# Hybrid attention and FFN kernel: router coefficients spread by DMA in float32, routing and stage edges moved further ahead

**Trace summary.** The page is one execution under the profiler, slowest core; times in us unless marked ns, Lnnn a source line. Parts: engine busy times, 40 slices in busy tenths (PEclk is TensorE's granted clock), DMA queues, the critical chain, the costliest instruction groups (busy, mean ns, idle before and its releaser), DMA issues.

```text
span 1654.5 us, 40671 instructions
## 1 busy us (share of the span) xinstructions
PE 1555.5 (94%) x14759; PEld 943.5 (57%) x14759; DVE 1216.7 (74%) x4249; ACT 903.5 (55%) x1459; POOL 361.2 (22%) x532
## 2 busy tenths in 40 slices
PE   2898999999999998999999899999999996999999
PEld 0344444444444443666665677777777775666665
DVE  1888889899989994777777456565656656777775
ACT  1376777677777766444443455555555552444443
POOL 3244445444445434000001000000000001000000
PEclk9699999999999999999999999999999998999999
DMA  4655544544444420000000000000000000000000
GB/s 81 116 76 89 78 63 69 68 68 71 75 62 63 70 47 2 1 0 0 0 0 1 2 2 2 2 2 2 2 2 2 3 2 2 1 26 0 25 25 26
DMA packets 59972, 50.97 MB, mean 31 GB/s; under 512 B 8108, under 2 KB 58268, under 8 KB 59804
## 3 DMA queue, kind: packets, MB, share of 16 engines
q1 hardware_dynamic: 57332, 47.06, 17.9%
q10 hardware_dynamic: 2472, 1.67, 0.6%
HBM read 5.87 MB, written 4.19 MB: 6 GB/s over the span
## 4 chain that ended last, share of the span: by engine, by line
PE 74%; DMA 6%; DVE 5%; SPq 5%; ACT 4%; issue 3%; POOL 1%; ACTq 0%; DVEq 0%; POOLq 0%
PE f_ps_out L1184 9%; PE l_ps_attn L1582 8%; PE f_ps_gate L1198 8%; PE f_ps_up L1201 8%; PE ps_pv L763 6%; PE ps_max L699 5%; PE l_ps_feat L1607 4%; PE ps_exp L725 4%; PE l_ps_pv L1621 4%; DMA q_stack<-max_rows 3%; DMA k_stack<-parts 3%; SPq L395 2%; SPq L369 2%; DVE probs L585 2%; PE l_ps_feat L1600 2%
## 5 line engine op out<-in xcount | busy, mean ns | idle before, releaser
L585 DVE CUSTOM_DVE_ANT_0 probs<-ps_max,mask_neg 128x512 bf16<-128x512 f32 (+3 forms) x1024 | 449.0, 483 | 75.7 <-PE ps_max L699 75.4
L501 ACT ACTIVATE probs<-ps_exp 128x512 f32<-128x512 f32 x640 | 349.5, 602 | 154.7 <-PE ps_exp L725 143.7
L699 PE MATMUL ps_max<-k_stack,q_stack 72*128 72x512 bf16 (+3 forms) x1024 | 256.5, 314 | 32.1 <-DMA k_stack<-parts 16.7
L1459 DVE TENSOR_TENSOR l_attn<-l_ps_attn,causal 128x1024 f32<-128x1024 f32 x128 | 156.8, 1225 | 168.6 <-PE l_ps_attn L1582 168.6
L725 PE MATMUL ps_exp<-q_stack,k_stack 75*128 75x512 bf16 (+3 forms) x1024 | 247.4, 305 | 13.3 <-DMA q_stack<-max_rows 9.9
L1015 ACT ACTIVATE f_silu<-f_ps_gate 128x512 f32<-128x512 f32 x160 | 95.7, 598 | 222.8 <-PE f_ps_gate L1198 222.3
L1184 PEld LDWEIGHTS f_ps_out<-w_down,f_hidden 128*128 128x128 f32 x1280 | 165.1, 191 | 53.5 <-issue 35.0
L699 PEld LDWEIGHTS ps_max<-k_stack,q_stack 72*128 72x128 bf16 x1024 | 81.2, 100 | 181.1 <-DVE row_max L585 106.1
L456 POOL TENSOR_SCALAR_AFFINE_SELECT probs<-probs 128x768 f32<-128x768 f32 x128 | 111.2, 869 | 283.1 <-ACT probs L501 283.1
L1184 PE MATMUL f_ps_out<-w_down,f_hidden 128*128 128x128 f32 x1280 | 171.4, 277 | 0.7 <-DVE x_all L1110 0.7
L763 PE MATMUL ps_pv<-probs,v_aug 128*32 128x512 f32 (+3 forms) x2048 | 166.1, 443 | 3.4 <-POOL probs L459 2.7
(11 more groups left out here) (153 smaller groups left out, 2233.5 us busy)
## 6 DMA issues: line engine op xcount, KB each, us to landing
q_stack<-parts SPq DMA_DIRECT2D x288, 64.0 KB
k_stack<-parts SPq DMA_DIRECT2D x279, 64.0 KB
out_x<-x_all SPq DMA_DIRECT2D x3, 1024.0 KB, 5.1
x_all<-in_L_attn_a_x SPq DMA_DIRECT2D x3, 256.0 KB, 10.9
q_stack<-max_rows ACTq DMA_DIRECT2D x32, 24.0 KB
k_stack<-parts ACTq DMA_DIRECT2D x9, 64.0 KB
out_x<-x_all SPq DMA_DIRECT2D x1, 512.0 KB, 3.2
out_x<-x_all SPq DMA_DIRECT2D x2, 256.0 KB, 3.1
```

Source lines behind the costliest of these rows:

```text
L501: act.activation(dst, src, ACT.Exp, scale=SCALE).then_inc(exp_done, 1)
L585: return dve.tensor_tensor_reduce(summed_rows((PP * p + n) % 3)[:, col:col + w], bank[:, col:col + w], g.mask_neg[:, T - w:T], 1.0, LOWEST ...
L699: return pe.matmul(bank[:, col:col + 128 * (j + 1)], qs[0:ROWS, hl, 128 * j:128 * j + 128], ks[0:ROWS, hl, 0:128 * (j + 1)], start=True, s ...
L1459: dve.tensor_tensor(attn[:, u % 2, k].rearrange("p r j t -> p (r j) t"), ps_attn[:, :, :].rearrange("p r (j t) -> p (r j) t", j=TILES), g. ...
```

**Starting point.**

| | us |
|---|---|
| median of 3 runs | 1658.5 |
| lowest, highest | 1651.71, 1661.27 |
| profiled execution's own time | 1656.24 |
| its span in the profile | 1654.5 |
| TensorE (PE) busy in the span | 1555.5 (94%) |
| VectorE (DVE) busy | 1216.7 (74%) |
| ScalarE (ACT) busy | 903.5 (55%) |
| GpSimd (POOL) busy | 361.2 (22%) |
| first gate matmuls of the two FFNs begin at | 656.84 and 1400.16 |
| the FFNs' additions to x, first and last, begin at | 681.5 and 1651.1 |
| DMA, stretch 680 to 880 | 0 GB/s |

**Task.**

```python
x = x + attn_a(layernorm(x))   # causal softmax attention, 16 heads of 8
x = x + ffn(layernorm(x))
x = x + attn_b(layernorm(x))   # causal linear attention, relu features of width 64
x = x + ffn(layernorm(x))      # the same weights again

def ffn(x):
    shared = (silu(x @ shared_gate) * (x @ shared_up)) @ shared_down
    probs = softmax(x @ router)                       # 8 per token
    top, idx = top_k(probs, 2)
    coef = (one_hot(idx, 8) * top[..., None]).sum(2)  # 8 per token, 6 of them zero
    gate = einsum('th,ehd->etd', x, experts_gate)
    up = einsum('th,ehd->etd', x, experts_up)
    y = einsum('etd,edh->eth', silu(gate) * up, experts_down)
    return einsum('eth,te->th', y, coef) + shared
```

**Change tried.** The three-part bf16 coefficients, the 0/1 matrix and the spreading matmuls go. The coefficients stay in float32 in every fourth column of a tile; TensorE turns them, ScalarE (VectorE for the first batch) copies them, and the DMA queue of SyncE writes each expert's row to 64 partitions of a float32 buffer in SBUF: 8 transfers of 128 KB for a batch, two buffers in turn. The routing of batch e+1 runs during batch e, its norm three batches ahead. Both FFNs are written out in full instead of a loop. PSUM's eight banks are divided anew, with banks of their own for turned inputs, logits and coefficients. At the edges more of the next stage is done early: norms of three batches and routing of two ahead of an FFN; one gate and up pair ahead of the last scores; norm, projections and first features of the linear attention in the last two batches of the first FFN. The diff, cut to its core:

```diff
@@ -680,16 +666,26 @@
                     pad_projection(dve, g, slots_marked, g.proj_padded)
                 if s == FFN_NORM:
                     dve.wait_ge(cols_scored, PP * PU * (NU - 2))
-                    dve.wait_ge(x_added, 4)
+                    dve.wait_ge(x_added, 6)
                     g.ffn1.clear(dve)
-                    g.ffn1.norm(dve, 0, 0)
+                    g.ffn1.norm(dve, 0)
+                if s == FFN_NORM + 2:
+                    g.ffn1.normed_out_by_vector(dve, 0)
+                    g.ffn1.norm(dve, 1)
                 if s == FFN_NORM + 3:
-                    g.ffn1.norm(dve, 0, 1)
+                    g.ffn1.shift_logits(dve, 0)
                 if s == FFN_NORM + 4:
-                    g.ffn1.shift_logits(dve, 0, 0)
+                    g.ffn1.normed_out_by_vector(dve, 1)
+                    g.ffn1.norm(dve, 2)
+                if s == FFN_NORM + 5:
+                    for k in range(g.ffn1.ROUTE):
+                        g.ffn1.route_step(dve, 0, k)
+                    g.ffn1.shift_logits(dve, 1)
                 if s == FFN_NORM + 6:
-                    for k in range(g.ffn1.ROUTE):
-                        g.ffn1.route_step(dve, 0, 0, k)
+                    g.ffn1.rows_out_by_vector(dve, 0)
+                if s == FFN_NORM + 7:
+                    for k in range(5):
+                        g.ffn1.route_step(dve, 1, k)
             run(dve, step)
...
                 for n in range(PP):
+                    if s == NP and n == 3:
+                        pe.wait_ge(exp_done, PP * NP - 1)
...
+        def spread_rows(sp, e):
+            sp.wait_ge(coef_rows_done, e + 1)
+            if e >= 2:
+                sp.wait_ge(weighted, PR * (e - 1))
+            for x in range(E):
+                r, n = x % 2, x // 2
+                sp.dma_start(coef_all[64 * r:64 * r + 64, e % 2, n, :],
+                             coef_rows[4 * x:4 * x + 1, :].unsqueeze(1).to_broadcast([1, 64, T]))\
+                    .then_inc(spread, 16)
...
+            spread_rows(sp, 0)
+            for e in range(NB + 1):
+                if e + 1 < NB:
+                    spread_rows(sp, e + 1)
...
+        def rows_out(act, e):
+            act.wait_ge(coef_turned, e + 1)
+            if e:
+                act.wait_ge(spread, SPREADS * e)
+            act.activation(coef_rows[:, :], ps_coef[0:4 * E, :], ACT.Copy).then_inc(coef_rows_done, 1)
...
+                    if n == 1 and e + 2 < NB:
+                        normed_out(act, e + 2)
+                    if n == 2 and e + 1 < NB:
+                        rows_out(act, e + 1)
+                    if n == 4 and e + 2 < NB:
+                        exponentials(act, e + 2)
+                    silu_tile(act, e, n)
+                    if out is None:
+                        g.linear.prepare_on_scalar(act, e, n)
...
                 ins = dve.tensor_reduce(rank[:, :, :], above[:, :, :, :], axis=AX.X, op=ALU.add)
             if k == 8:
-                ins = dve.scalar_tensor_tensor(out=coef[:, :, :], in0=rank[:, :, :], scalar=1.5,
+                if e:
...
+        def gate_tile(dve, e, n):
+            at = CH * e + n
+            dve.wait_ge(silu_done, at + 1)
+            dve.wait_ge(up_done, at + 1)
+            if e:
+                dve.wait_ge(down_done, CH * (e - 1) + n + 1)
+            dve.tensor_tensor(hidden[:, n, :], ps_up[at % 2][:, :], silu[:, at % 2, :], ALU.mult)\
+                .then_inc(gated_done, 1)
+        def weigh_tile(dve, e, n):
+            if n == 0:
+                dve.wait_ge(spread, SPREADS * (e + 1))
+            dve.wait_ge(gated_done, CH * e + n + 1)
+            dve.tensor_tensor(hidden[:, n, :], hidden[:, n, :], coef_all[:, e % 2, n, :], ALU.mult)\
+                .then_inc(weighted, 1)
...
-                        for k in ROUTE_BEFORE.get(n, ()):
-                            route_step(dve, i, e + 1, k)
-                    if live(i, e) and not last:
-                        dve.wait_ge(gated_done, upto(i, 2 * CH, CH * e + n + 1))
-                        dve.wait_ge(spread, upto(i, 2 * PR, PR * e + n + 1))
-                        dve.wait_ge(down_done, upto(i, 2 * CH, CH * (e - 1) + n + 1))
-                        dve.tensor_tensor(hidden[:, n, :], ps_coef[n % 2][:, :], gated[:, par, :], ALU.mult)\
...
+                    if n == 2 and e:
+                        add_to_x(dve, e - 1)
+                    if n == 3 and e + 2 < NB:
+                        shift_logits(dve, e + 2)
+                    if e < NB:
+                        gate_tile(dve, e, n)
+                        if n < PR:
+                            weigh_tile(dve, e, n)
+                    if n == 0 and e + 1 < NB:
+                        for k in range(FIRST_HALF, ROUTE):
+                            route_step(dve, e + 1, k)
+                    if n == 1 and e + 3 < NB:
+                        if e < 2:
+                            dve.wait_ge(f.x_ready, f.x_per_batch * (NB if e else 4))
+                        stats(dve, e + 3)
+                    if n == 3 and e + 3 < NB:
+                        apply_norm(dve, e + 3)
+                    if n == 4 and e + 2 < NB:
+                        for k in range(FIRST_HALF):
+                            route_step(dve, e + 2, k)
+                    if out is None:
+                        g.linear.prepare_on_vector(dve, e, n)
...
+        def turn_coefficients(pe, e):
+            pe.wait_ge(route, ROUTE * (e + 1))
+            if e:
+                pe.wait_ge(coef_rows_done, e)
+            for j in range(TILES):
+                last = pe.transpose(ps_coef[0:4 * E, 128 * j:128 * j + 128],
+                                    coef[:, j].rearrange("p e w -> p (e w)"), g.ident[:, :])
+            last.then_inc(coef_turned, 1)
...
-                                  coef_rows[:, :], start=True, stop=True).then_inc(spread, 1)
-                    if n >= 2 and live(i, e):
-                        down(i, e, n - 2)
...
+                    if e < NB and (e, n) not in f.begun:
+                        gate_and_up(pe, e, n)
+                    if n < 2 and e:
+                        down(pe, e - 1, n + 3)
+                    if n >= 2 and e < NB:
+                        if (e, n) == (0, 2):
+                            f.out_free(pe)
+                        down(pe, e, n - 2)
+                    if n == 0 and e + 2 < NB:
+                        if e == 0:
+                            f.turn_free(pe)
+                        turn_normed(pe, e + 2)
+                    if n == 1 and e + 1 < NB:
+                        turn_coefficients(pe, e + 1)
+                    if n == 2 and e + 2 < NB:
+                        logits(pe, e + 2)
+                    if out is None:
+                        g.linear.prepare_on_tensor(pe, e, n)
...
+            if e == NB - 1:
+                for dst, h in halves.get(n, ()):
+                    act.wait_ge(feat_done, 1 if n == 3 else 2 + halves[4].index((dst, h)))
+                    act.activation(dst[:, 0, 2 * h:2 * h + 2, :], ps_feat[:, 2 * h:2 * h + 2, :], ACT.Relu)\
...
+        def prepare_on_vector(dve, e, n):
+            if (e, n) == (NB - 3, 4):
+                dve.wait_ge(before.x_added, 2)
+                norm(dve, 0, 0)
+            if (e, n) == (NB - 2, 4):
+                dve.wait_ge(xn_turned, 1)
+                norm(dve, 0, 1)
+            if (e, n) == (NB - 1, 0):
+                dve.wait_ge(value_ones, 4)
+                v_out(dve, 0, 0)
...
                     emit_ln_apply(dve, g, i, ahead, xn, ln_mv, ln_rstd, rstd_done, xn_done)
+                if s == NU - 4:
+                    dve.wait_ge(x_added, 3)
+                    g.ffn3.clear(dve)
+                    g.ffn3.norm(dve, 0)
                 if s == NU - 2:
-                    dve.wait_ge(x_added, 2)
-                    g.ffn3.clear(dve)
-                    g.ffn3.norm(dve, 0, 0)
+                    g.ffn3.norm(dve, 1)
+                if s == NU - 1:
+                    for k in range(g.ffn3.ROUTE):
+                        g.ffn3.route_step(dve, 0, k)
                 if s == NU:
-                    g.ffn3.norm(dve, 0, 1)
-                    g.ffn3.shift_logits(dve, 0, 0)
+                    g.ffn3.norm(dve, 2)
...
+        def prepare_on_tensor(pe, e, n):
+            if (e, n) == (NB - 2, 1):
+                pe.wait_ge(before.xn_t_done, NB)
+                turn_normed(pe, 0, 0)
+            if (e, n) == (NB - 2, 2):
+                q_project(pe, 0, 0)
+            if (e, n) == (NB - 2, 3):
+                k_project(pe, 0, 0)
+            if (e, n) == (NB - 2, 4):
+                v_project(pe, 0, 0)
+            if (e, n) == (NB - 1, 3):
+                pe.wait_ge(before.shifted_done, NB)
+                pe.wait_ge(before.coef_rows_done, NB)
+                pe.wait_ge(g.proj_padded, GROUP)
+                pe.wait_ge(k_full_done, 1)
+                feature_products(pe, 0, KEY, (0, 1))
+            if (e, n) == (NB - 1, 4):
```

(221 more changed lines are left out.)

314 lines of the change are left out of this document (112 added, 202 removed).

**Effect.** Slower: a run takes 18.1% more time than it did.

The changed kernel took 1956.3 us (median of 4 runs, 1954.0 to 1962.4), the kernel before 1657.1 us beside it: a ratio of 1.181, interval 1.177 to 1.186. The forecast was 1614 us.

What follows compares the result with a forecast made beforehand. The prediction took TensorE to bound the kernel where the change acts, with VectorE staying below it. It summed 1658.5 - 31 (inside the FFNs) - 13 (edges) = 1614.5 us and predicted 1614 us, range 1600 to 1640.

Steps and rivals of the forecast that it cites:

- The cost of the transfers: FFNs: 1 MB per batch, read from a few partitions, was thought unlikely to make VectorE wait; no time counted for it.
- late transfers: FFNs: rows 2.5 us late per batch would lose 80 us over 32 batches, about 1695 us; slower by over 0.5%: 0.07.
- The lead: FFNs: a batch's rows of coefficients have about a batch of lead, so VectorE waiting for them was held unlikely.
- 31 us gained inside the FFNs: FFNs, on TensorE: 28 us from spreading matmuls plus 6 us from weight-load waits, less about 3 us for float32 turning.
- the spreading matmuls that leave TensorE's queue: FFNs: four per batch in 32 batches, 128 x 0.22 = 28 us leave TensorE's queue.
- 13 us gained at the edges: Edges of the FFNs: half of TensorE's idle time, smaller waits and half-speed work there, 13 us in all.
- a clock lost at the edges: After idle time at three edges TensorE's granted clock is 0.50; half-speed work costs 2 to 3 us at each.

**Why the prediction was wrong.**

The kernel was forecast to fall to 1614 us and rose to 1956.3 us. The main cause is shown: each of the 256 new transfers reads one SBUF partition 64 times, and such reads are slow. With as many transfers of the same size to the same destinations, but read from 64 partitions (the experts' weighting is left out by that), the kernel took 1644.9 us, 311 us less.

**The cost of the transfers (the failed step).** A batch is 512 tokens, and each of the 32 batches of the two FFNs has eight transfers of 128 KB. The forecast said that a batch's rows had about a batch of lead and that a VectorE waiting for them was unlikely. It named late transfers as the way to a slower kernel, priced at 80 us for 2.5 us of delay per batch, and gave that a small chance. The mechanism was named, but its size and its likelihood were wrong. A batch's 1 MB took 21.1 us (13.36 us for seven issues, 7.77 us from the eighth to its landing), longer than the 15.8 us batch of the kernel before, so at that pace a lead of one batch would not have hidden it.

**The lead.** There was none, since the last four routing steps of the next batch stand on VectorE behind the wait for the rows of this one. Transfers, wait, routing, turning and copy form one loop of 21.1 + 3.9 = 25.06 us per batch. With the routing steps moved ahead of the wait a batch took 21.9 us, 3.2 us less, and the kernel 1862.7 us; with a second row buffer too, 1834.5 us, since TensorE's order of work then closed a loop over two batches (43.3 us on average). So the order of work costs 94 to 122 us, but only because the reads are slow: with fast reads the original order has no wait for rows at all.

**What makes the reads slow.** With the eight rows in partitions 0 to 7 instead of 0, 4, 8 to 28, the same transfers took 37.9 us per batch and the kernel 2494.0 us. Each transfer still read a single partition, so neighbouring partitions share a read path, and at 27.7 GB/s over the batch the transfers got what one such path gives. With rows four partitions apart 1 MB in 21.1 us is 50 GB/s. The Trainium skill, SBUF — State Buffer, Door 1: The DMA port swizzle, says that DMA bandwidth depends on how many of the SBUF's ports the partitions reach, and puts four neighbours on one port at about 27 GB/s; the trace with the rows together agrees. An estimate by that figure could have bounded the changed kernel's transfers before: its eight rows lie on eight ports, which gives 4.9 us per batch if all were read at once and 39 us one after another. The 21.1 us lie between, and what sets them there stays open. The kernel before already had transfers that read 64 partitions, in its attention stage, and an issue of these took 0.61 us (median).

**31 us gained inside the FFNs.** The forecast took this mostly from the spreading matmuls that leave TensorE's queue. They did leave it, 4 x 0.22 = 0.88 us per batch. Even with fast reads, though, a batch fell only from 15.8 to 15.6 us. VectorE's statistics (1.3 us), which had stood a tile earlier, now stood right ahead of its addition of the finished batch to x, and TensorE, with one bank for the outputs, waited 0.5 to 0.8 us per batch for that addition; in the kernel before it waited in every second batch, 0.4 us at most. With the reads fast and the addition ahead of the statistics a batch took 14.82 us and the kernel 1625.0 us. That is 1 us per batch less than in the kernel before, as forecast. From its first to its last addition the second FFN fell from 229.5 to 214.8 us, close to its half of the 31 us; the first, which also takes in work of the linear attention, only from 236.2 to 231.7 us. So the term was sized rightly as work on TensorE, and the step that failed was to count it as time without asking whether the new order on VectorE would still release TensorE in time.

**13 us gained at the edges.** In the kernel with fast reads the first addition of the first FFN came 4.3 us earlier (677.13 against 681.46), the wait from that FFN's last addition to the linear attention's first mask fell from 10.1 to 2.1 us, and from the last mask to the second FFN's first addition it was 3.2 us less (38.8 against 42.0). Against that the work moved into the end of the first FFN lengthened its last four distances between additions by 6.2 us (68.4 against 62.2), and the linear attention itself took 4.7 us more (456.5 against 451.8 us from first to last mask). Together the edges give about 5 us instead of 13, so this term was too large as well. Which of the moved pieces costs the 4.7 us was not tried.

**The clock.** In the changed kernel TensorE waits 7.8 us per batch for the coefficients (62.7 us in 8 waits) and its granted clock in 700 to 900 us is 0.84, against 1.00 in the kernel before; after such a pause two gate matmuls took 1.71 us from start to start instead of 0.86, at the lower of the two levels (1.2 GHz). With fast reads the clock is 0.98. It is a consequence of the waits. The reverse effect, a clock lost at the edges, was in the forecast with 2 to 3 us each; no run separates it from the idle time around it.

**What to carry to other kernels.**

Price a broadcast by DMA from the side that is read: here how many partitions, and which, the source spans made the difference, at the same bytes and packets. Before counting on a lead, follow the transfer's trigger back through the program order of every engine; if it stands behind a wait for the transfer before, there is none. When work leaves the bottleneck engine, look for the wait that will end last in its place, here an addition right behind statistics that had stood a tile earlier.

**What was not expected of the hardware.**

- A busy DMA is no sign of bytes moved. In the stretch 700 to 900 us the 16 engines were busy for 0.63 at 43 GB/s in the changed kernel, for 0.29 at 64 GB/s when 64 partitions were read, and for 0.76 at 26 GB/s with the rows together.
- The price shows up in the issuing queue as well. The first two issues of a group took 0.46 and 0.60 us in both kernels that read single partitions; the later ones took 1.6 to 4.0 us with rows four apart and up to 4.8 us with neighbours. With 64 partitions read, the median of all issues was 0.60 us. This suggests that SyncE's queue was held back by transfers already in flight.
